# Attention output as a pipeline of blocks, routing in halves, four rope value copies

## The edit

The rope projection keeps four value copies in place of two, and starts its projections one block of layer norm later. `attention_output` and `experts0` become one stage. The attention output runs one block per step, with the phases of up to four blocks interleaved, four head buffers, and the normed rows and their transposes written straight to `XN` and `XNT`. The routing is done in two halves of 16 tiles: the first half inside the attention output and between the first expert products, the second half after the first three expert blocks. Loops over batches are written out over blocks.

```diff
-        self.vs = sb("rp_vs", [P, 2, TPB, D])
+        self.vs = sb("rp_vs", [P, self.HELD, TPB, D])
...
-                             self.vs[:, u, :, gi * GH * DH:(gi + 1) * GH * DH]).then_inc(self.s_vst[u], 16)
+                             self.vs[:, m % self.HELD, :, gi * GH * DH:(gi + 1) * GH * DH]
+                             ).then_inc(self.s_vst[m % self.HELD], 16)
...
         def between(n):
-            if n == 0:
+            if n == 1:
                 pe.wait_ge(self.s_ld, 96)
                 for t in range(2):
                     mm = pe.transpose(PS[0:self.DC, 7, t * P:(t + 1) * P], self.wc[:, t, :], IDN[:, :])
                 mm.then_inc(self.s_wt, 1)
-            elif n == 1:
+            elif n == 2:
                 pe.wait_ge(self.s_w, 1)
                 for t in range(2):
                     mm = pe.matmul(PS[:, 6, t * P:(t + 1) * P], self.wcT[:, t, :], self.wkv[:, t, :], start=True, stop=True)
                 mm.then_inc(self.s_wt, 1)
-            else:
-                if n == 2:
+            elif n >= 3:
+                if n == 3:
                     pe.wait_ge(self.s_w, 6)
-                project(n - 2)
+                project(n - 3)
 
         self.ln.tensor(pe, between)
-        project(NBLK - 2)
-        project(NBLK - 1)
+        for m in range(NBLK - 3, NBLK):
+            project(m)
...
         def values(m):
-            u = m % 2
             act.wait_ge(self.s_pv, m + 1)
-            if m >= 2:
-                act.wait_ge(self.s_vst[u], 16 * NG * (m // 2))
-            act.activation(self.vs[:, u, :, :], PS[:, 6, :].rearrange("p (j c) -> p j c", j=TPB), ACT.Copy).then_inc(self.s_v, 1)
+            if m >= h:
+                act.wait_ge(self.s_vst[m % h], 16 * NG * (m // h))
+            act.activation(self.vs[:, m % h, :, :], PS[:, 6, :].rearrange("p (j c) -> p j c", j=TPB), ACT.Copy).then_inc(self.s_v, 1)
 
...
         def between(n):
-            if n >= 3:
-                values(n - 3)
-                high(n - 3)
             if n >= 4:
-                mid(n - 4)
+                values(n - 4)
+                high(n - 4)
+            if n >= 5:
+                mid(n - 5)
 
         self.ln.scalar(act, between)
-        for m in range(NBLK - 3, NBLK):
+        for m in range(NBLK - 4, NBLK):
...
+    HELD = 4
...
+    HT = NT // 2
+
+    LAST = NBLK - 2
...
+        def banks(n):
+
+            return (6, 7) if n < LAST else (0, 1)
+
         with nc.Block() as block:
+            @block.sync
+            def _(sp):
+                def heads(n):
+                    b, u = divmod(n, 2)
+                    if n >= HELD:
+                        sp.wait_ge(s_o, n - HELD + 1)
+                    sp.dma_start(ot[:, n % HELD, :, :], O[NG * b + 1:NG * (b + 1) + 1, :, u * BT:(u + 1) * BT].rearrange(
+                        "g p s -> p g s")).then_inc(s_ot[n % HELD], 16)
+
+                for n in range(HELD):
+                    heads(n)
+                sp.dma_start(n2[:, :], broadcast_rows(a["L0_ffn_norm2_w"], P, D)).then_inc(s_ew, 16)
+                sp.dma_start(low[:, :], broadcast_rows(a["c_lower0"], P, E0 * E0)).then_inc(s_ew, 16)
+                sp.dma_start(wi[:, 0, :], a["L0_ffn_W_shared_in"]).then_inc(s_ew, 16)
+                sp.dma_start(wi[:, 1, :], a["L0_ffn_W1_shared"]).then_inc(s_ew, 16)
+                sp.dma_start(ws[:, :, :], a["L0_ffn_W_shared_out"].rearrange("(f p) d -> p f d", p=P)).then_inc(s_ew, 16)
+                for f in range(FT):
+                    sp.dma_start(w2[:, f, :, :], a["L0_ffn_W2_experts"][:, f * P:(f + 1) * P, :].rearrange(
+                        "e p d -> p e d")).then_inc(s_ew, 16)
+                for n in range(HELD, NBLK):
+                    heads(n)
+                sp.wait_ge(s_ew, 7 * 16)
+
             @block.tensor
             def _(pe):
+                def turn_heads(n):
+                    pe.wait_ge(s_ot[n % HELD], 16 * (n // HELD + 1))
+                    pe.wait_ge(s_sa, n)
+                    for j in range(TPB):
+                        for gi in range(NG):
+                            mm = pe.transpose(PS[:, j, gi * P:(gi + 1) * P], ot[:, n % HELD, gi, j * P:(j + 1) * P], IDN[:, :])
+                    mm.then_inc(s_o, 1)
+
...
+                def turn_rows(n):
+                    pe.wait_ge(s_x1, n + 1)
+                    pe.wait_ge(s_xt, n)
+                    for j in range(TPB):
+                        mm = pe.transpose(PS[:, banks(n)[0], j * P:(j + 1) * P], XN[:, TPB * n + j, :], IDN[:, :])
+                    mm.then_inc(s_x1T, 1)
+
...
+                for k in range(NBLK + 3):
+                    if k < NBLK:
+                        turn_heads(k)
+                    if 1 <= k <= NBLK:
+                        turn_back(k - 1)
+                    if k >= 3:
+                        turn_rows(k - 3)
+                    if 1 <= k <= NBLK:
+                        project(k - 1)
+                    if k == NBLK + 1:
+
+                        pe.wait_ge(s_ew, 7 * 16)
+                        pe.wait_ge(s_T, NBLK)
+                        pe.wait_ge(s_ya, NBLK)
+                        up(0, 0)
+                    elif k == NBLK + 2:
+
+                        pe.wait_ge(s_xt, LAST)
+                        pe.wait_ge(s_lg, LAST)
+                        up(0, 1)
+                    if k >= 3:
+                        logits(k - 3)
+                up(0, 2)
+                up(0, 3)
+                for n in range(NBLK):
+                    u = n % 2
+                    pe.wait_ge(s_h, len(UNITS) * (n + 1))
+                    if n == 0:
+                        pe.wait_ge(s_lg, NBLK)
+                    for j in range(TPB):
+                        up(n + 1, j)
+                        if j == 0:
+                            pe.wait_ge(s_y, 2 * (n // 2))
...
+                def normalise(n):
+                    u, heads = n % 2, PS[:, 0:TPB, :].rearrange("p j (h c) -> p (j h) c", c=VW)
+                    dve.wait_ge(s_o, n + 1)
+                    dve.reciprocal(rc[:, u, :], heads[:, :, DH]).then_inc(s_rc, 1)
+                    dve.wait_ge(s_rc, n + 1)
+                    if n >= 2:
+                        dve.wait_ge(s_saT, n - 1)
+                    dve.tensor_tensor(sa[:, u, :, :].rearrange("p j (h d) -> p (j h) d", d=DH), heads[:, :, 0:DH],
+                                      bc(rc[:, u, :], [[1, TPB * H0], [0, DH]]), ALU.mult).then_inc(s_sa, 1)
+
...
+                def norm(n):
+                    u = n % 2
+                    dve.wait_ge(s_ra, n + 1)
+                    for j in range(TPB):
+                        ins = dve.scalar_tensor_tensor(XN[:, TPB * n + j, :], ya[:, u, j, :], ra[:, u, j:j + 1], n1[:, :],
+                                                       ALU.mult, ALU.mult)
+                    ins.then_inc(s_x1, 1)
+
...
+                for k in range(NBLK + 2):
+                    if 2 <= k:
+                        mean(k - 2)
+                    if k < NBLK:
+                        normalise(k)
+                    if k == 2:
+                        dve.wait_ge(s_w, 96)
+                    if 2 <= k:
+                        norm(k - 2)
+                    if k >= 4:
+                        read_logits(k - 4)
+                    if 1 <= k <= NBLK:
+                        residual(k - 1)
+                    if k == NBLK - 1:
+                        differences(0)
+                    elif k == NBLK:
+                        shares(0)
+                dve.wait_ge(s_ew, 7 * 16)
+                ranks(0, 0)
+                read_logits(NBLK - 2)
+                hidden(0, 0)
+                ranks(0, 1)
+                read_logits(NBLK - 1)
+                hidden(0, 1)
+                differences(1)
+                dve.tensor_scalar(n2[:, :], n2[:, :], 0.5, None, ALU.mult).then_inc(s_n2, 1)
+                hidden(0, 2)
+                hidden(0, 3)
+                dve.wait_ge(s_n2, 1)
+                dve.wait_ge(s_x1, NBLK)
+                for n in range(NBLK):
+                    u = n % 2
...
+                    if n == 0:
+                        shares(1)
+                    elif n == 1:
+                        ranks(1, 0)
+                    elif n == 2:
+                        ranks(1, 1)
...
+                for k in range(1, NBLK + 3):
+                    if k <= NBLK:
+                        copy_back(k - 1)
+                    if k >= 3:
+                        copy_rows(k - 3)
+                    if k <= NBLK:
+                        squares(k - 1)
+                    if k == NBLK - 1:
+                        exps(0)
+                    elif k == NBLK + 1:
+                        silu(0, 0)
+                    elif k == NBLK + 2:
+                        silu(0, 1)
+                silu(0, 2)
+                silu(0, 3)
+                exps(1)
                 for n in range(NBLK):
```

(216 more changed lines are left out.)

267 lines of the change are left out of this document (38 added, 229 removed).

## The program it belongs to

```python
def _L0_ffn_ref(src, ...):          # D=128, H=16, DH=8, HID=256, E=8 in 2 groups of 4, TOPK=2
    q = (src @ Wq)...; k = (src @ Wk_c @ Wk)...; v = (src @ Wv_c @ Wv)...
    q = _apply_rope(q, sin, cos); k = _apply_rope(k, sin, cos)
    attn = jax.nn.softmax(jnp.einsum('bhqd,bhkd->bhqk', q, k) / np.sqrt(DH), axis=-1)
    sa = jnp.einsum('bhqk,bhkd->bhqd', attn, v)
    sa = sa.transpose(0, 2, 1, 3).reshape(Bb, Tt, C) @ Wo
    x = _rmsnorm(src + sa, norm1_w)
    flat = x.reshape(S, C)
    shared = _swiglu(flat @ W_shared_in) @ W_shared_out
    g_probs = jax.nn.softmax(flat @ Wg_gate + group_bias, -1)
    e_logits = flat @ We_gate + expert_bias     # softmax inside the best group, times its probability
    topv, topi = jax.lax.top_k(p_expert, TOPK)
    w = zeros.at[rows, topi].set(topv)
    h = _swiglu(flat @ W1_shared)
    routed = sum(h @ W2_experts[e] * w[:, e:e + 1] for e in range(E))
    return _rmsnorm(x + shared + routed, norm2_w)

x = x + 0.5 * _L0_ffn_ref(_layernorm(x), ...)
x = x + _L0_attn_ref(_layernorm(x), ...)
x = x + 0.5 * _L0_ffn_ref(_layernorm(x), ...)
# ... second mixture of experts, causal attention, second mixture of experts
```

## The kernel as it stood

| what | before |
| --- | --- |
| median of 3 runs | 4431.97 us (4431.1 to 4435.25) |
| the profiled execution's own time | 4431.71 us |
| its span | 4429.9 us |
| PE busy | 3906.3 us (88%) |
| DVE busy | 3176.9 us (72%) |
| ACT busy | 2043.0 us (46%) |
| POOL busy | 1110.8 us (25%) |
| mean granted TensorE clock | 0.936 |

### One profiled run, no edit

One profiled execution on the slowest core, in us unless ns is written; L12 is line 12 of the kernel. 1 busy time (PEld: TensorE's weight loads), 2 busy tenths in 40 slices (PEclk: granted clock), 3 DMA queues, 4 the chain that ended last, 5 costly groups with the idle time before them and its releaser, 6 DMA issues. The chain is left out here.

```text
span 4429.9 us, 63827 instructions
## 1 busy us (share of the span) xinstructions
PE 3906.3 (88%) x23153; PEld 1788.0 (40%) x23153; DVE 3176.9 (72%) x6950; ACT 2043.0 (46%) x3038; POOL 1110.8 (25%) x944
## 2 busy tenths in 40 slices
PE   5999999969798779999998796848999999999866
PEld 2222222254344422222222544834444444444366
DVE  6999999736666688999996466665555555656476
ACT  2577777631154326777775311523333333333334
POOL 1000000000231110000000012744444444444466
PEclk8899999979899979999999797969999999999978
DMA  4111111120210031111112201520000000000045
GB/s 111 42 42 44 42 40 40 36 94 1 70 33 1 11 94 37 44 42 41 40 40 58 66 0 48 158 83 2 2 2 2 2 2 2 2 2 2 6 135 144
DMA packets 323362, 184.06 MB, mean 42 GB/s; under 512 B 169926, under 2 KB 283258, under 8 KB 323050
## 3 DMA queue, kind: packets, MB, share of 16 engines
q1 hardware_dynamic: 306698, 145.33, 12.3%
q0 software_dynamic: 14624, 34.37, 3.1%
q10 hardware_dynamic: 1728, 0.28, 0.0%
HBM read 109.91 MB, written 68.68 MB: 40 GB/s over the span
## 5 line engine op out<-in xcount | busy, mean ns | idle before, releaser
L724 DVE TENSOR_REDUCE ra_mh<-PS 128x1 f32<-128x512 f32 x2144 | 1342.6, 682 | 99.7 <-PE PS L597 90.9
L677 ACT ACTIVATE ra_p<-PS 128x1024 f32<-128x1024 f32 x1040 | 1012.0, 1021 | 478.0 <-PE PS L604 469.7
L597 PE MATMUL PS<-ra_k,ra_q 72*128 72x512 bf16 x2144 | 751.6, 393 | 15.3 <-DVE ra_mh L724 9.0
L604 PE MATMUL PS<-ra_q,ra_k 75*128 75x512 bf16 x2080 | 622.9, 380 | 1.7
L2203 ACT ACTIVATE ca_p<-PS 128x1024 f32<-128x1024 f32 (+3 forms) x384 | 311.1, 810 | 572.1 <-PE PS L2113 368.3
L613 PE MATMUL PS<-ra_p,ra_va 128*32 128x512 f32 x4192 | 570.1, 608 | 0.3
L2263 DVE TENSOR_REDUCE ca_mh<-PS 128x1 f32<-128x512 f32 (+3 forms) x768 | 388.4, 552 | 155.0 <-PE PS L2073 125.7
L2241 POOL TENSOR_TENSOR ca_s<-ca_s,ca_p 128x1024 f32<-128x1024 f32 (+3 forms) x256 | 414.4, 1619 | 234.5 <-ACT ca_p L2203 229.2
L597 PEld LDWEIGHTS PS<-ra_k,ra_q 72*128 72x128 bf16 x2144 | 202.0, 97 | 671.4 <-DVE ra_mh L724 503.5
L572 POOL DMA_DIRECT2D o_heads<-ra_ot x134 | 70.6, 531 | 1556.6 <-ACT ra_ot L683 1556.6
L2104 PE MATMUL PS<-ca_q,ca_k 64*128 64x512 f32 (+3 forms) x1536 | 344.2, 524 | 0.0
(11 more groups left out here) (270 smaller groups left out, 5494.6 us busy)
## 6 DMA issues: line engine op xcount, KB each, us to landing
ra_k<-k_parts SPq DMA_DIRECT2D x136, 144.0 KB
ra_q<-q_parts SPq DMA_DIRECT2D x136, 144.0 KB
o_heads<-ra_ot POOLq DMA_DIRECT2D x134, 128.0 KB, 2.8
ao_ot<-o_heads SPq DMA_DIRECT2D x16, 1024.0 KB, 6.3
f_xg<-expert_tokens SPq DMA_DIRECT2D x56, 256.0 KB, 4.7
expert_outputs<-f_yb SPq DMA_DIRECT2D x56, 256.0 KB, 2.3
expert_tokens<-X SPq DMA_DIRECT2D x28, 256.0 KB
q_parts<-rp_parts SPq DMA_DIRECT2D x48, 128.0 KB, 2.4
```

Source lines behind the costliest of these rows:

```text
L597: pe.matmul(PS[:, 5 + place % 3, :], Q[0:KMAX, u, j, t * P:(t + 1) * P], K[0:KMAX, u, j, h * BT:(h + 1) * BT], start=True, stop=True).then ...
L604: mm = pe.matmul(PS[:, j, :], K[0:KROWS, ub, j, (step % KT) * P:(step % KT + 1) * P], Q[0:KROWS, ub, j, (step // KT) * BT:(step // KT + 1) ...
L677: act.activation(PR[:, s % 2, PH * pair:PH * (pair + 1), :], PS[:, PH * pair:PH * (pair + 1), :], ACT.Exp, scale=float(DH) ** -0.5).then_i ...
L724: dve.tensor_reduce(mh[:, pair, c // HALVES, c % HALVES:c % HALVES + 1], PS[:, bank, :], AX.X, ALU.max).then_inc(s_max, 1)
```

## On the chip

Change in run time: -1.6%.

The changed kernel takes 4361.48 us (median of 4 runs, 4358.59 to 4364.19) against 4432.88 us for the kernel before, measured beside it: a ratio of 0.9838, 95% interval 0.9821 to 0.9856, so 71.4 us less. On another occasion the same two took 4359.46 and 4429.1 us, ratio 0.9840 (0.9824 to 0.9857). The forecast was 4384 us, 4366 to 4403: the right side, but 22 us too timid.

What follows compares the result with a forecast made beforehand. It took waits and round trips around TensorE's work, 14.6 us a pair at an unchanged clock of 0.70, as what could be saved: 2 x 10 + 2 x 14 = 48 us, giving 4384 us, range 4366 to 4403.

Steps and rivals of the forecast that it cites:

- Projection, said to be 10 us a pass: End of the rope projection: four value copies remove ScalarE's long store wait, 9 us a pass plus 1 for the weights' wait.
- A block of the attention output, said to cost 7.7 us: Attention output: TensorE's work is 7.3 us a block, about 7.7 with small bubbles once a pipeline fills the round trips.
- an extra outside its sum: Attention output to first expert sum: TensorE's clock stays at 0.70; denser work at a higher one would be extra, no size.
- Second tile's experts said to start 21 us earlier: Routing: with half the tiles ranked before and between first products, TensorE takes up the second tile at about 980, not 1001.81.
- it was to end 8 us earlier: Attention output: eight blocks with the fill end about 8 us before 972.93, two of four first products already in.
- 7 us given back between the expert blocks: Expert blocks: the second half's shares and ranks, about 8 us of VectorE, move between the first blocks, costing 7 us.
- The way to the other side: Attention output and experts: blocks over 9.9 us, late head loads and full routing stalls give about 4450 us; slower 0.02.
- Its third part: Expert blocks: the moved routing stalls TensorE in full, one part of the slower case of about 4450 us; slower 0.02.

## Afterwards

### Why the prediction was wrong: the gain was half as large again

The main cause of the 71 us is that TensorE waits less and, where it no longer waits, works at a higher clock: first, it no longer waits behind a value store at the end of the projection (with the projection's part of the change alone the kernel took 4400.65 us against 4427.24, 26.6 us less); second, and larger (the other 45 us), the attention output runs as a pipeline, in which a pair of blocks takes 10.93 us instead of 19.84. With the projection's part and the pipeline but all routing in one piece, as before the change, the kernel took 4349.78 us against 4427.24, a ratio of 0.9820, where the whole change has 0.9840. The routing in halves is therefore not a source of the gain.

- **Projection, said to be 10 us a pass: mechanism right, size too small.** The traces show 11.1 and 16.0 us. The waits for value stores, 31.4 us of ScalarE in the first pass, are gone, and the maxima start 15.2 us earlier; the next thing to wait for is the q load, 5.9 us, as was said. In the first pass 4 us of the lead are lost again: the main loop begins at 117.6 us instead of 132.8, and the granted clock was 0.50 from 100 to 120 us and 0.80 from 120 to 140, so it began at half clock. That reading is from traces only; with the projection's part alone the stretch from 120 to 140 us had a clock of 0.90, and the attention output's first load was issued 13.1 us earlier instead of 11.1.
- **A block of the attention output, said to cost 7.7 us: this is the step that failed.** It costs 5.45 us. The estimate took TensorE's busy time of the kernel before, 14.6 us a pair, as fixed work that a pipeline can only pack. It wasn't fixed: in the pipeline the same instructions are busy 9.74 us. Of the 8.9 us that a pair lost, 5.0 are these shorter operations and 3.9 filled idle time. The prediction saw the granted clock of 0.70 and still said that it stays as it was, naming a higher one only as an extra outside its sum; in the middle of the pipeline it went to 1.00. That idle time held it down was tested: with twelve useless products put into TensorE's wait, and nothing reordered, the granted clock of a pair rose from 0.67 to 0.86, its logits fell from 3.43 to 1.91 us and the pair from 19.84 to 16.91 us, and the whole kernel from 4427.24 to 4421.36 us (ratio between 0.9972 and 0.9991). That the remaining step, to 1.00, is idle time too was not tested by itself. By the Trainium skill, "TensorE: Matmul & The Clock Gate", section "HAM oscillation — how this bites in real kernels", TensorE falls back to half rate where it waits for transfers between short pieces of work, and starts each next piece cold; the traces agree, here with waits for VectorE: 3.66 us of idle ahead of the transposes of the normed rows in the kernel before and 0.67 to 0.77 of the clock over its pairs.
- **Second tile's experts said to start 21 us earlier: it was 36.** The start moved from 1001.81 to 954.51 us, 47.3 us, of which 11.1 came with the projection's lead. The pipeline accounts for most of the difference: it was to end 8 us earlier and ended 20 us earlier, for from its first transpose to its last logits it took 57.7 us instead of 77.2, and two of the four first products were in by then.
- **7 us given back between the expert blocks: mechanism right, size far too small.** From the start of the second tile's experts to the last block's sum the changed kernel loses 15 us of its lead (47.3 to 32.2), and 17 from the first expert sum on. TensorE waits 10.8 us in all for the inserted work (3.37, 4.15 and 3.26), which was estimated at 8 us and takes 10.3 (8.4 in one piece: two of its VectorE operations took 1.17 instead of 0.17 and 2.17 instead of 1.22 us, both while GpSimd added a block into X). What was left out is that the products behind such a wait ran at a lower clock, 5.40 to 6.45 us instead of 3.60 us. With fourteen useless products put into each of those three waits they took 3.70 us, and the kernel 4349.86 us against 4359.46. With the same work in one piece ahead of the blocks the kernel took 4341.6 us.
- **The way to the other side**, that a block costs over 9.9 us because it waits in turn for the other engines and for late head loads, did not come: once the pipeline ran, TensorE waited for a head load once in each pass, for 0.25 and 2.4 us. Its third part, that the moved routing stalls TensorE in full, did: the three waits add up to 10.8 us.

Two errors had opposite signs. A clock taken as constant hid about 13 us of gain in the first pass's attention output (TensorE is busy 56.3 us from its first transpose to the expert stage in the kernel before, and 43.6 us for the same work in the changed kernel; in the second pass the difference is 15 us) and about 6 us a pass of loss in the expert blocks. The gain is less than four pairs at 5.0 us, as the first two blocks ran at 0.61 of the clock and the tail at 0.56.

### What to carry to other kernels

Where TensorE's granted clock is under 1 and its idle time comes in pieces of a few microseconds, its busy time is not a floor: estimate the packed version with the operation times of a stretch at full clock, and its first and last part at the lower one (here 0.61 and 0.56). Count a small job inserted between two stretches that TensorE fills twice, once for the wait and once for the slow products behind it (10.8 and 6.5 us a pass here); put several such jobs in one place, ahead of the steady state. And a store that frees a buffer can be held up by a batch of loads that the same engine issues first (here from 75.94 to 83.01 us, with ScalarE waiting 15.2 us for a store behind them), so more copies of the buffer may be worth more than the store's own transfer time: two more, with the projections started a block later, brought 26.6 us.

### What the runs showed of the hardware

- Useless work can pay: twelve extra products a pair made the kernel before 0.18% faster (0.09 to 0.28%), and fourteen in each of three waits the changed one 9.6 us faster.
- A stretch that is mostly transposes can have TensorE's full clock. In the pipeline they are 3.16 of 4.87 us of a block's work (1.96, 0.60 and 0.60 us), and the granted clock is 1.00; one of the heads' transposes has a median of 273 ns, against 421 ns in the kernel before. The Trainium skill, "TensorE: Matmul & The Clock Gate", section "Part 4: PE-mode transpose", says that the full rate doesn't engage for transpose mode. Here the measurement differs, in a mix with other products, and it decides for such a mix; the rows show these transposes as products with the identity and don't name a mode.
- The clock doesn't fall behind every short pause. In the changed kernel's pipeline, with pauses of 0.25 to 0.34 us, the granted clock is 1.00. At its tail there are pauses of 0.66 and 0.71 us: in the first pass the clock of the following 10.5 us is 0.56 and the first four expert products take 3.62 us; in the second pass, behind the same two pauses, the first four take 1.88 us, and the next four 3.13 behind one more pause of 1.75 us. In its projection, with 1.23 us of pause ahead of each group of eight products, the clock from 58 to 78 us is 1.00. What decides between them no run here separates.
